# Softmax attention: scores from 48 rows of float32r in two array halves instead of 96 rows of bf16, with both heads' products of one kind side by side

## What was changed

Queries and keys are split into two float32r parts instead of three bf16 parts. Each head takes 48 rows (queries: first part twice, rest once; keys: first, rest, first), one head in rows 0 to 47 of the array, the other in rows 64 to 111. The stack of transposes is now float32, with both heads in one transpose, in two halves of four. In a step, the four probability scores and the four second scores stand as: both heads' probability scores of the first 512 queries, both heads' second scores of the first 512 keys; then the transposes, if any, and the value products; then the same for the second 512. A bank pair of the second scores now belongs to a head.

```diff
 QK = H + KV
-NSPLIT = 6
-KS = NSPLIT * HD
+KS = 3 * HD
...
-        kst = sb("kst", [P, 2, TB * P], BF16, where=tctx)
+        qs = sb("qs", [P, 2, TB, P], F32R, where=tctx)
+        ks = sb("ks", [P, TB, P], F32R, where=tctx)
+        qst = sb("qst", [P, 4, TB * P], F32R, where=tctx)
+        kst = sb("kst", [P, 2, TB * P], F32R, where=tctx)
         vst = sb("vst", [P, 2, TB, VW], where=tctx)
         pp = sb("pp", [P, 8, 512], where=tctx)
         m1 = sb("m1", [P, 2, TB], where=tctx)
-        nm = sb("nm", [P, 2, 2 * TB], BF16, where=tctx)
-        nmt = sb("nmt", [4 * TB, P], BF16, where=tctx)
+        nm = sb("nm", [P, 2, 2 * TB], F32R, where=tctx)
+        nmt = sb("nmt", [4 * TB, P], F32R, where=tctx)
 
         pvs = xb[:, 1, :]
...
             rotated(NT - 1, 1)
             dve.wait_ge(sem("att_qk"), NT)
-            dve.memset(kst[KS:KS + 2, :, :], 1.0).then_inc(sem("att_preset"), 1)
+            dve.memset(qs[:, :, :, :].bitcast(F32).rearrange("p a t (j c) -> p (a t j) c", j=2)[:, :, KS:HALF], 0.0)\
+               .then_inc(sem("att_preset"), 1)
+            dve.memset(ks[:, :, :].bitcast(F32).rearrange("p t (j c) -> p (t j) c", j=2)[:, :, KS:HALF], 1.0)\
+               .then_inc(sem("att_preset"), 1)
...
-        TURNS = 5
+        TURNS = 6
         PAIR = 2
+        TH = TB // 2
...
-        def stacks_done(kv, d, j):
-
-            return 10 * kv + TURNS * (d // 2) + 2 + 2 * (d % 2) + j
+        def stacks_done(kv, d, h):
+
+            return 2 * TURNS * kv + TURNS * (d // 2) + 2 + 2 * (d % 2) + h + 1
+
+        def rows(j, n):
+
+            return slice(HALF * j, HALF * j + n)
...
-            def keys(kv, e):
+            def keys(kv, e, h):
                 n = 2 * kv + e
                 if not exists(n, 2 * KV):
                     return
-                if not fixed_below(n, 1):
-                    pe.wait_ge(sem("stack_sb"), TURNS * n)
+                if h == 1:
+                    pe.wait_ge(sem("stack_sb"), TURNS * n + 1)
+                elif not fixed_below(n, 1):
+                    pe.wait_ge(sem("nmt_ready"), 2 * n - 1)
                 pe.wait_ge(sem("k_stacked"), n + 1)
-                for t in range(TB):
-                    mm = pe.transpose(TRB[0:KS, t * P:(t + 1) * P], ks[:, t, :], identb[:, :])
+                for t in range(TH):
+                    mm = pe.transpose(TR[:, t * P:(t + 1) * P], ks[:, h * TH + t, :].bitcast(F32), ident[:, :])
                 mm.then_inc(sem("stack_ps"), 1)
 
-            def queries(kv, d, j):
+            def queries(kv, d, h):
                 u = 4 * kv + d
                 if not exists(u, UNITS):
                     return
-                if j == 0 or fixed_below(u, 1):
-                    pe.wait_ge(sem("stack_sb"), stacks_done(kv, d, j) - 1)
+                if h == 1 or d % 2 == 0 or fixed_below(u, 2):
+                    pe.wait_ge(sem("stack_sb"), stacks_done(kv, d, h) - 1)
                 else:
-                    pe.wait_ge(sem("nmt_ready"), u)
+                    pe.wait_ge(sem("nmt_ready"), u - 1)
                 pe.wait_ge(sem("q_stacked"), u + 1)
-                for t in range(TB):
-                    mm = pe.transpose(TRB[0:KS, t * P:(t + 1) * P], qs[:, d % 2, t, j, :], identb[:, :])
+                for t in range(TH):
+                    mm = pe.transpose(TR[:, t * P:(t + 1) * P], qs[:, d % 2, h * TH + t, :].bitcast(F32), ident[:, :])
                 mm.then_inc(sem("stack_ps"), 1)
 
-            def score(kv, d, i):
+            def score(kv, d, t, i):
 
                 u = 4 * kv + d
                 if not exists(u, UNITS):
                     return
-                j, t, hf = i // (2 * TB), i // 2 % TB, i % 2
-                if i % (2 * TB) == 0:
-                    pe.wait_ge(sem("stack_sb"), stacks_done(kv, d, j))
-                if hf == 0 and not fixed_below(16 * u + i // 2, 2):
-                    pe.wait_ge(sem("max_read"), 16 * u + (i // 2 - 1))
-                mm = pe.matmul(SB[t % 2][:, hf, :], qst[0:KS, d % 4, j, t * P:(t + 1) * P],
-                               kst[0:KS, d // 2 % 2, hf * 512:(hf + 1) * 512], start=True, stop=True)
+                hf, n = i // 2, i % 2
+                j = 1 - n
+                if t == 0 and i == 0:
+                    pe.wait_ge(sem("stack_sb"), stacks_done(kv, d, 1))
+                if hf == 0 and not fixed_below(16 * u + 2 * t + n, 2):
+                    pe.wait_ge(sem("max_read"), 16 * u + (2 * t + n - 1))
+                mm = pe.matmul(SB[n][:, hf, :], qst[rows(j, KS), d % 4, t * P:(t + 1) * P],
+                               kst[rows(j, KS), d // 2 % 2, hf * 512:(hf + 1) * 512], start=True, stop=True)
                 if hf == 1:
...
+            def turns(kv, st):
+
+                for h, offset in ((0, -16), (1, -15)):
+                    if (e := at_step(st, offset, 16)) is not None:
+                        keys(kv, e, h)
+                for h, offset in ((0, -14), (1, -13)):
+                    if (d := at_step(st, offset, TB)) is not None:
+                        queries(kv, d, h)
+                if (d := at_step(st, 12, TB)) is not None:
+                    turn_out(kv, d)
+                if (d := at_step(st, -3, TB)) is not None:
+                    maxima(kv, d)
+
             def step(kv, st):
-                if (e := at_step(st, -15, 16)) is not None:
-                    keys(kv, e)
                 g, d, kt = SPAN * kv + st, st // TB, st % TB
                 runs = exists(g, SPAN * KV)
                 if runs and kt == 0:
                     pe.wait_ge(sem("rows_in"), 32 * (4 * kv + d + 1))
-                for i in range(4):
-                    if i == 2:
-                        for j, offset in ((0, -14), (1, -10)):
-                            if (dq := at_step(st, offset, TB)) is not None:
-                                queries(kv, dq, j)
+                for hf in range(2):
+                    if hf == 1:
+                        turns(kv, st)
                         values(kv, st - 1)
-                    if runs:
-                        if not fixed_below(4 * g + i, 2):
-                            pe.wait_ge(sem("probs"), 4 * g + (i - 1))
-                        j, hf = i // 2, i % 2
-                        pe.matmul(ST[i % 2][:, :], kst[0:KS + 2, d // 2 % 2, kt * P:(kt + 1) * P],
-                                  qst[0:KS + 2, d % 4, j, hf * 512:(hf + 1) * 512], start=True, stop=True)\
-                          .then_inc(sem("score1"), 1)
-                    for n in ((), (), (0,), (1, 2, 3))[i]:
-                        score(kv, (st + 12) // TB, 4 * ((st + 12) % TB) + n)
-                if (d := at_step(st, 11, TB)) is not None:
-                    turn_out(kv, d)
-                if (d := at_step(st, -3, TB)) is not None:
-                    maxima(kv, d)
+                    for j in range(2):
+                        if runs:
+                            if not fixed_below(4 * g + 2 * hf + j, 2):
+                                pe.wait_ge(sem("probs"), 4 * g + 2 * hf + (j - 1))
+                            pe.matmul(ST[j][:, :], kst[rows(j, KS + 2), d // 2 % 2, kt * P:(kt + 1) * P],
+                                      qst[rows(j, KS + 2), d % 4, hf * 512:(hf + 1) * 512], start=True, stop=True)\
+                              .then_inc(sem("score1"), 1)
+                    for n in range(2):
+                        score(kv, (st + 12) // TB, (st + 12) % TB, 2 * hf + n)
...
-                act.activation(kst[0:KS, e % 2, :], TRB[0:KS, :], ACT.Copy).then_inc(sem("stack_sb"), 1)
-
-            def queries(kv, d, j):
+                act.activation(kst[:, e % 2, h * 512:(h + 1) * 512], TR[:, :], ACT.Copy).then_inc(sem("stack_sb"), 1)
+
+            def queries(kv, d, h):
...
+                act.activation(qst[:, d % 4, h * 512:(h + 1) * 512], TR[:, :], ACT.Copy).then_inc(sem("stack_sb"), 1)
 
...
-                        act.activation(pp[:, 4 * (st % 2) + i, :], ST[i % 2][:, :], ACT.Exp, scale=0.25)\
+                        act.activation(pp[:, 4 * (st % 2) + 2 * (i % 2) + i // 2, :], ST[i % 2][:, :], ACT.Exp, scale=0.25)\
                            .then_inc(sem("probs"), 1)
-                        if i == 0 and e is not None:
-                            keys(kv, e)
-                elif e is not None:
-                    keys(kv, e)
-                for j, offset in ((0, -14), (1, -10)):
+                for h, offset in ((0, -16), (1, -15)):
+                    if (e := at_step(st, offset, 16)) is not None:
+                        keys(kv, e, h)
+                for h, offset in ((0, -14), (1, -13)):
                     if (d := at_step(st, offset, TB)) is not None:
-                        queries(kv, d, j)
...
                     flat_m = m1[:, :, :].rearrange("p a c -> p (a c)")
                     chain(dve.tensor_scalar(nm[:, 0, :], flat_m, -1.0, None, ALU.mult))
```

(119 more changed lines are left out.)

## What the kernel has to compute

```python
def _L1_attn_ref(x, wq, bq, wk, bk, wv, bv):
    ...
    xq = (x @ wq + bq).reshape(B, S, H, D)
    xk = (x @ wk + bk).reshape(B, S, KV, D)
    xv = (x @ wv + bv).reshape(B, S, KV, D)
    ...
    q = _rope(xq, cos, sin)
    k = _rope(xk, cos, sin)
    k = jnp.repeat(k, REP, axis=2)
    v = jnp.repeat(xv, REP, axis=2)
    scores = jnp.einsum('bqhd,bkhd->bhqk', q, k) / jnp.sqrt(jnp.float32(D))
    probs = jax.nn.softmax(scores.astype(jnp.float32), axis=-1)
    out = jnp.einsum('bhqk,bkhd->bqhd', probs, v).reshape(B, S, E)
```

## The kernel as it stood

| what | value |
|---|---|
| time, median of 3 runs | 3760.26 us |
| span of the profiled execution | 3759.2 us |
| busy: TensorE, VectorE, ScalarE, GpSimd | 3533.6, 2070.0, 1481.9, 953.0 us |
| row maxima, line 1562 | 512 of 1220 ns |
| exponentials, line 1520 | 1024 of 599 ns; two in a row take 1.09 us |
| scores, line 1480, and second scores, line 1412 | 1024 of 386 ns, 1024 of 389 ns |
| value products, line 1441 | 2048 records of 606 ns |
| granted TensorE clock, 3000 to 3500 us | 1.00 |

### Its profile

The page is one execution under the profiler, slowest core; times in us unless marked ns, Lnnn a source line. Parts: engine busy times, 40 slices in busy tenths (PEclk is TensorE's granted clock), DMA queues, the critical chain, the costliest instruction groups (busy, mean ns, idle before and its releaser), DMA issues.

```text
span 3759.2 us, 67446 instructions
## 1 busy us (share of the span) xinstructions
PE 3533.6 (94%) x22170; PEld 2697.4 (72%) x22170; DVE 2070.0 (55%) x3183; ACT 1481.9 (39%) x2674; POOL 953.0 (25%) x1137
## 2 busy tenths in 40 slices
PE   6899999999999999999999999968779999999976
PEld 5799999999999999999999999846553333333324
DVE  4544444444444444444444444446777777777746
ACT  2222222222222222222222222223417877777864
POOL 2222222222222222222222222213451222222204
PEclk9999999999999999999999999978879999999988
DMA  1200000000000000000000000110000000000001
GB/s 68 75 16 28 18 15 21 25 15 17 29 15 17 27 18 17 27 18 17 27 18 15 28 18 15 57 35 0 1 0 1 2 1 1 1 1 1 1 1 45
DMA packets 27276, 70.70 MB, mean 19 GB/s; under 512 B 4752, under 2 KB 9552, under 8 KB 22704
## 3 DMA queue, kind: packets, MB, share of 16 engines
q1 hardware_dynamic: 26608, 67.56, 5.3%
q10 hardware_dynamic: 576, 2.10, 0.1%
HBM read 60.99 MB, written 8.39 MB: 18 GB/s over the span
## 4 chain that ended last, share of the span: by engine, by line
PE 88%; issue 3%; DVE 3%; ACT 3%; POOL 2%; DMA 0%; DVEq 0%; ACTq 0%; POOLq 0%; SPq 0%
PE psum L629 19%; PE psum L614 19%; PE psum L687 10%; PE psum L1480 6%; PE psum L1441 6%; PE psum L390 6%; PE psum L1412 5%; PE psum L707 3%; PE psum L673 3%; PE psum L709 3%; PE psum L668 3%; PE psum L659 1%; PE psum L366 1%; PE psum L1399 1%; ACT pp L1520 1%
## 5 line engine op out<-in xcount | busy, mean ns | idle before, releaser
L1562 DVE TENSOR_REDUCE m<-psum 128x1 f32<-128x1024 f32 x512 | 603.0, 1220 | 206.5 <-PE psum L1412 206.4
L1520 ACT ACTIVATE pp<-psum 128x512 f32<-128x512 f32 x1024 | 558.5, 599 | 146.3 <-PE psum L1480 132.1
L772 ACT ACTIVATE kvt<-psum 128x512 f32<-128x512 f32 x256 | 153.5, 599 | 1077.8 <-PE psum L629 1077.8
L867 DVE SCALAR_TENSOR_TENSOR y<-gate,at 128x512 f32<-128x512 f32 x128 | 168.7, 1318 | 640.4 <-ACT at L788 640.4
L860 DVE TENSOR_TENSOR x<-psum,x 128x512 f32<-128x512 f32 x512 | 352.0, 689 | 208.3 <-PE psum L687 205.3
L629 PE MATMUL psum<-w_hi,xa_hi 128*128 128x256 f32 x2048 | 392.2, 293 | 0.0
L1480 PE MATMUL psum<-qst,kst 98*128 98x512 bf16 x1024 | 358.2, 386 | 18.9 <-ACT pp L1520 17.3
L1480 PEld LDWEIGHTS psum<-qst,kst 98*128 98x128 bf16 x1024 | 95.2, 97 | 377.6 <-ACT pp L1520 337.4
L902 POOL TENSOR_TENSOR w_lo<-w_raw,w_hi 128x512 fp32r<-128x512 f32 x131 | 169.2, 1305 | 761.2 <-ACT w_hi L742 761.2
L629 PEld LDWEIGHTS psum<-w_hi,xa_hi 128*128 128x128 f32 x2048 | 314.0, 190 | 22.1
L629 PE MATMUL psum<-w_lo,xa_hi 128*128 128x256 f32 x2048 | 327.2, 281 | 0.0
(11 more groups left out here) (239 smaller groups left out, 5988.1 us busy)
## 6 DMA issues: line engine op xcount, KB each, us to landing
w_raw<-in_w_heads SPq DMA_DIRECT2D x33, 1024.0 KB, 4.7
ow_raw<-in_ow_heads SPq DMA_DIRECT2D x32, 256.0 KB, 2.6
x<-in_x SPq DMA_DIRECT2D x4, 1024.0 KB, 14.1
dt_tab<-in_decay SPq DMA_DIRECT2D x32, 128.0 KB, 2.0
x_kept<-x SPq DMA_DIRECT2D x1, 4096.0 KB, 16.1
x_in<-x_kept SPq DMA_DIRECT2D x4, 1024.0 KB, 9.1
out_x<-x SPq DMA_DIRECT2D x2, 2048.0 KB, 7.3
stage<-in_wqkv SPq DMA_DIRECT2D x1, 1536.0 KB, 7.6
```

What stands on the lines that cost most here:

```text
L867: dve.scalar_tensor_tensor(y1[:, :], gate[:, :], 1.0, at[:, :], ALU.add, ALU.mult)\
L1520: act.activation(pp[:, 4 * (st % 2) + i, :], ST[i % 2][:, :], ACT.Exp, scale=0.25)\
L1562: dve.tensor_reduce(m1[:, i // TB, i % TB:i % TB + 1], SB[i % 2].rearrange("p h n -> p (h n)"), AX, ALU.max).then_inc(sem("max_read"), 1)
```

## A guess before measuring

One TensorE and VectorE cycle was taken to bound the attention loop: 8 x 4.5 + 2.3 us of transposes = 38.3 us a unit instead of 25.8, 400 us more over 32 units. Forecast 4160 us, range 4060 to 4330.

## Timing with the edit

Change in run time: +22.5%.

The changed kernel took 4607.49 us (median of 4 runs, 4605.04 to 4609.73) against 3760.69 us before: ratio 1.2251, 95% interval 1.2233 to 1.2268. The attention stage, from the first row maximum to the last, grew from 2789.6 to 3606.9 us (817 us) to 2787.5 to 4437.7 us (1650 us); the stages ahead of it start and end as they did.

What follows compares the result with a forecast made beforehand.

Steps and rivals of the forecast that it cites:

- The cycle: Attention loop: two reductions, awaited product, value products, probability scores and releasing product in sequence, 4.5 us a step against 2.9.
- awaited product: Bank 1's first-half score product, waiting for the previous step's second reduction; 0.19 + 0.22 us with its weight load.
- releasing products: After the value products: a pair of probability scores, about 0.3 us, then 0.4 to the end of the product releasing VectorE.
- The clock: Attention loop: a lower granted clock while TensorE waits could add another 100 us.
- What was to be given back: Off the cycle: fewer rows for ScalarE's copies, less GpSimd work, two heads at once, counted at 0.1 to 0.2 us a step.
- The way to the other side: Reductions do not hold TensorE; ScalarE sets the pace at 20.6 us a unit, kernel 3600 us; faster given 0.05.

## Review

### Why the prediction was right in its direction and its cycle, and wrong in its size

The forecast was 4160 us, 4060 to 4330; the kernel took 4607.5 us against 3760.7. The main cause of the 847 us is the new order of the second scores, which ties TensorE and VectorE into one cycle, made worse by a TensorE clock of 0.59 that the 48-row products leave in that cycle. With the order alone changed, in bf16 and 96 rows, the kernel took 4217.9 us against 3760.9 (457 us). With the order undone and all the rest of the change kept it took 3843.4 us (82 us). The two add up to 539; the other 308 us arise only where both stand together, and there the clock falls.

- **The cycle.** The forecast was that both bank pairs are opened ahead of the value products and completed behind them, so that two maxima, an awaited product, the value products and the releasing products come one after the other: 4.5 us a step. It held, a little low: with the order alone changed a step took 4.59 us, and with the whole change but scores over all rows 4.85 us, both at full clock. From the start of the two maxima to the product that waits for them pass 2.41 us in the changed kernel and in both of these runs. At a clock of 1.00 throughout, the kernel with scores over all rows took 4224.3 us, still inside the range.
- **The clock: the step that failed.** The forecast counted at full clock and said that a lower granted clock "could add another 100 us"; no row stood behind that figure. The granted clock was 0.59, mostly the lower of its two levels, 1.2 instead of 2.4 GHz. The value products took 1.87 us instead of 1.00, the awaited product 0.72 instead of about 0.44, the releasing products 1.25 instead of 1.00 (the second figures from the run with scores over all 128 rows): 6.25 us a step. With the scores over all 128 rows and the same order the clock was 1.00 and the kernel took 4224.3 us, so this term is worth about 383 us, not 100. It is probably more, since half-height products side by side would be shorter at the same clock. It alone carried the time past 4330 us, the upper end.
- **Why the clock fell.** The order alone didn't do it (0.86 to 0.97 with 96-row bf16 products), the 48-row products alone didn't (1.00 with the order undone), and float32r didn't (1.00 with scores over all rows in the same order). Filling TensorE's wait with four 48-row products left the clock at 0.57 to 0.64 with TensorE busy 95% of the time; filling it with four 128-row products gave 0.58 to 0.90, 0.75 in the mean. Two heads side by side are not the reason: with both heads' products in one half, where none overlap, it was 0.55 to 0.62. Nor are the values in the value products: with only the exponentials' scale changed the time was 4607.0 us. The forecast had no term for how many rows a product fills. The Trainium skill (TensorE: Matmul & The Clock Gate, "What's actually happening") says that the gate is set "based on how busy the PE has been recently". That section's two levels, 1.2 and 2.4 GHz, agree with this case, where the same value products took 1.87 us at the one and 1.00 us at the other. But busy time as the profile records it doesn't order these runs: 95.4 of 100 us gave 0.60 and 85.3 gave 1.00. Here the measurement decides, and in these runs the height of the products counted as well. Whether that is the number of rows or the placing in one half of the array stays open, and so does why four full-height products a step brought the clock back only in part.
- **What was to be given back.** The forecast put ScalarE's shorter copies, less GpSimd work and the overlap off the cycle, and counted at most 0.2 us a step for the overlap. Even with the order undone nothing came back: a chain of TensorE and ScalarE (the awaited scores, the value products, the next score, the exponentials that free the banks) took 3.1 us a step against 2.9, and 3.8 us in most steps with transposes, all of which now stand ahead of the value products. The longest steps also became more: 114 of 255 took 3.6 us or longer, against 46 before. Putting the second scores head by head instead (3841.7 against 3843.4 us) changed neither the overlap nor the start of the maxima, and so not the time.
- **The way to the other side**, 3600 us if ScalarE set the pace, needed banks that come free early enough; in the changed order they did not. With the order undone it wasn't reached either (3843.4 us): ScalarE's exponentials and TensorE's scores wait for each other in each step.

What stays open: which of the 82 us with the order undone belong to float32r's longer weight loads and which to the place and number of the transposes; neither was run alone. Of the 457 us of the order some 70 are, by an estimate from its trace, steps in which the clock was down as well.

### What to carry to other kernels

Write down for every bank when it is opened, when it is full and when it is read: a bank that an engine with little slack reads should be filled by products that stand together, never with a long group of other work between its halves. Before splitting a product over row groups where TensorE has waits, allow for the lower clock over the whole stretch, also on the products that didn't change; then a full-height product can be the faster one (4224 against 4607 us here). And what the halves of a change cost apart (457 and 82 us) need not add up to what they cost together (847), so run each half alone.

### What the hardware showed that was not expected

- In the same order and the same number of float32r score products, the granted clock was 1.00 with products over 128 rows (4224.3 us) and 0.59 with products over 48 to 50 (4607 us), though TensorE's busy time was lower in the first (85.3 of 100 us against 88.9).
- Four extra 128-row products a step raised the clock from 0.59 to 0.75 in the mean (0.58 to 0.90) and still gave 4663.5 us: at the lower level they take 2.07 us and fill more than the wait they were put into.
- Row halves do work side by side: four 48-row products of 512 columns ended within 0.71 us at full clock, three 96-row products of before in 0.81 us. At the lower level two took 0.63 us in different halves and 1.05 us in the same one. The Trainium skill (TensorEngine Tiling (Array Packing), "Key Properties") says that different tiles can load weights and multiply in parallel, and the trace agrees. No time was won by it here: with the order undone the kernel took 3843.4 us, more than the 3760.9 before.
